# Four-layer block on 8 cores: experts' first products in f32 without a split, GpSimd's norm as product and addition, and late weights prepared in later steps

**Profiler page.** One profiled execution on the slowest core, in us unless ns is written; L12 is line 12 of the kernel. 1 busy time (PEld: TensorE's weight loads), 2 busy tenths in 40 slices (PEclk: granted clock), 3 DMA queues, 4 the chain that ended last, 5 costly groups with the idle time before them and its releaser, 6 DMA issues.

```text
span 206.0 us, 3541 instructions; the slowest of 8 cores (200.8 to 206.0 us)
## 1 busy us (share of the span) xinstructions
PE 171.3 (83%) x1098; PEld 148.0 (72%) x1098; DVE 145.0 (70%) x515; ACT 112.0 (54%) x334; POOL 75.3 (37%) x99
## 2 busy tenths in 40 slices
PE   4759499596985979999994579999799999998771
PEld 4617387396785979999993358978789976787660
DVE  6397838359882599597999996637797846386571
ACT  2233976558675758897945356673355563442310
POOL 2943604518809089246499800004100202000500
PEclk9957979999998799999999856999999999999996
DMA  4999999920089954900000000000000000000001
GB/s 124 293 336 323 359 180 165 253 92 0 3 197 307 282 207 150 297 16 3 0 5 0 0 0 0 2 3 0 0 2 3 0 0 3 0 0 0 3 2 51
DMA packets 6040, 18.85 MB, mean 91 GB/s; under 512 B 1725, under 2 KB 3462, under 8 KB 5254
## 3 DMA queue, kind: packets, MB, share of 16 engines
q0 software_dynamic: 2016, 10.75, 19.2%
q1 hardware_dynamic: 3862, 7.85, 13.0%
q10 hardware_dynamic: 144, 0.03, 0.1%
HBM read 20.46 MB, written 0.26 MB: 101 GB/s over the span
## 4 chain that ended last, share of the span: by engine, by line
PE 57%; DVE 18%; ACT 7%; POOL 5%; DMA 5%; issue 5%; SPq 0%; DVEq 0%; ACTq 0%; POOLq 0%
PE ps L694 7%; PE ps L1721 6%; PE ps L826 5%; DMA a_w_kx<-in_w_kx 5%; PE ps L799 5%; PE ps L785 4%; PE ps L1736 4%; DVE a_q_stats L518 4%; POOL a_q_norm L248 3%; PE ps L828 3%; PE ps L57 3%; PE ps L839 2%; DVE a_p L610 2%; ACT a_q_raw L346 2%; PE ps L703 2%
## 5 line engine op out<-in xcount | busy, mean ns | idle before, releaser
L1118 POOL TENSOR_TENSOR late_rstd<-late_mv,minus_half 128x1 f32<-128x1 f32 x6 | 3.6, 594 | 68.4 <-DVE late_mv L1389 68.4
L238 POOL TENSOR_TENSOR a_q_rstd<-a_q_var,minus_half 128x8 f32<-128x8 f32 x8 | 13.6, 1696 | 38.7 <-DVE a_q_var L522 38.7
L248 POOL TENSOR_SCALAR a_q_norm<-a_q_raw,a_q_stats,a_q_rstd 128x128 f32<-128x128 f32 x32 | 26.0, 823 | 0.8
L377 ACT ACTIVATE a_p<-ps,a_top 128x256 f32<-128x256 f32 x32 | 15.3, 479 | 20.1 <-DVE a_top L601 20.1
L799 PE MATMUL ps<-kT,a_qT 128*128 128x256 f32 x64 | 22.0, 429 | 4.3 <-ACT a_px L379 4.3
L600 DVE TENSOR_REDUCE a_top<-ps 128x1 f32<-128x256 f32 x32 | 13.4, 419 | 12.8 <-PE ps L800 12.3
L57 PE MATMUL ps<-ident 128*128 128x128 f32 x120 | 18.0, 306 | 2.6 <-POOL ident L256 2.6
L57 PEld LDWEIGHTS ps<-ident 128*128 128x128 f32 x120 | 17.0, 220 | 3.1 <-POOL ident L256 2.6
L694 PE MATMUL ps<-w_q,xs_q 128*128 128x256 f32 x128 | 18.4, 298 | 0.8 <-ACT a_q_raw L346 0.8
L694 PEld LDWEIGHTS ps<-w_q,xs_q 128*128 128x128 f32 x128 | 16.6, 199 | 3.3 <-issue 2.3
L1721 PE MATMUL ps<-w_q,xs_q 128*128 128x256 f32 x100 | 17.0, 295 | 1.3 <-issue 1.3
(11 more groups left out here) (246 smaller groups left out, 429.1 us busy)
## 6 DMA issues: line engine op xcount, KB each, us to landing
w_q<-in_w_q POOLq DMA_DIRECT2D x8, 512.0 KB, 17.4
late_up<-in_up SPq DMA_DIRECT2D x1, 2304.0 KB, 10.5
w_q<-in_up POOLq DMA_DIRECT2D x1, 2304.0 KB, 11.9
a_w_out<-in_w_out POOLq DMA_DIRECT2D x1, 2048.0 KB, 30.6
late_down<-in_down SPq DMA_DIRECT2D x1, 1152.0 KB, 13.7
a_w_k<-in_w_k POOLq DMA_DIRECT2D x2, 512.0 KB, 10.3
a_w_kx<-in_w_kx SPq DMA_DIRECT2D x1, 1024.0 KB, 10.7
a_w_v<-in_w_v POOLq DMA_DIRECT2D x2, 512.0 KB, 12.1
```

The source lines that it names most:

```text
L238: nc.gpsimd.tensor_tensor(q_rstd[:, s].rearrange("p t j -> p (t j)"), q_var[:, s].rearrange("p t j -> p (t j)"), minus_half[:, 0:4 * TT], ...
L248: last = nc.gpsimd.tensor_scalar(q_norm[:, s, 0, cols], q_raw[:, s, 0, cols], q_stats[:, s, 0, j, 1:2], q_rstd[:, s, 0, j:j + 1], ALU.subt ...
L377: nc.scalar.activation(p[:, s, t], ps[:, 2 + t, 0:S], ACT.Exp, bias=top[:, s, t, 0:1], accum_out=total[:, s, t, 0:1])
```

**Timings so far.**

- measured, median of 3: 208.47 us (208.38 to 208.59)
- profiled execution: 207.82 us; span 206.0 us on the slowest core (200.8 to 206.0)
- TensorE busy: 171.3 us, 83% of the span
- VectorE, ScalarE, GpSimd busy: 145.0, 112.0, 75.3 us
- GpSimd's norm, L248: 32 instructions, 26.0 us, 823 ns each
- experts' first products, L1721: 17.0 us for 100 of the f32r products
- shares of the chain that ended last: PE 57%, DVE 18%, ACT 7%, POOL 5%, DMA 5%, issue 5%

**Task.**

```python
# layer 0: attention over own rows and over the context, 16 heads of 128, 8 groups
q, qx = layer_norm(linear_fp8(ln(x)))          # each head of 128 normalised
core, xout = gqa(q, k, v), gqa(qx, kx, vx)     # softmax(q k^T / sqrt(128)) v
x = x + fp8(cat(core, xout) / smooth) @ wproj.T * scale
# layer 0: 8 routed experts (2 chosen) and a shared one
xf = ln(x)
scores = sigmoid(xf @ gate_w.T); sel = top_k(scores + expert_bias, 2)
rin = xf[tok] * score[tok]
h = silu(rin @ w1[e].T) * (rin @ w3[e].T)      # w1, w3: [128, 256]
routed = h @ w2[e].T                           # the same for the shared expert
x = x + routed + shared
# layer 1: attention with int8-rounded weights wq, wp, then adapters
x = x + (qdq(softmax(q k^T) v) @ qdq(wp).T + bp)
x = x + adapters(x)
```

**Patch.**

- The experts' first products take the f32 rows and the f32 weights as they are: 2 products in f32 a unit in place of 6 in f32r. Away with that are a second copy of the 2.3 MB of weights from memory (`up_highs_in`), GpSimd's nine subtractions (`up_lows`), and for the rows one ScalarE copy and one VectorE subtraction a tile.
- GpSimd's norm of a turn is x * rstd + shift in place of (x - mean) * rstd; VectorE makes the shift (128x4) once a turn, and GpSimd waits for it.
- VectorE rounds layer 1's weights in steps 14 and 15 in place of 10 and 11; what follows from them is later too (diagonals 16, own products 17, transposes 16, copies 17). In a step this work now stands ahead of the head's probabilities.
- The second half of the keys is made at place 5 in place of 4, and ScalarE copies a made turn ahead of the smoothing and the transposed probabilities.

```diff
-    MADE_AT = (-1, -1, -1, 1, 4, 6, 9, 13, 17)
+    MADE_AT = (-1, -1, -1, 1, 5, 6, 9, 13, 17)
...
-            pool.wait_ge(q_rstd_ready, TT * (m + 1))
+            pool.wait_ge(q_shift_ready, m + 1)
             wait(pool, qT_done, 2 * (m - 1))
             for j in range(4):
                 cols = slice(j * HD, (j + 1) * HD)
-                last = nc.gpsimd.tensor_scalar(q_norm[:, s, 0, cols], q_raw[:, s, 0, cols], q_stats[:, s, 0, j, 1:2],
-                                               q_rstd[:, s, 0, j:j + 1], ALU.subtract, ALU.mult)
+                last = nc.gpsimd.tensor_scalar(q_norm[:, s, 0, cols], q_raw[:, s, 0, cols], q_rstd[:, s, 0, j:j + 1],
+                                               q_shift[:, s, j:j + 1], ALU.mult, ALU.add)
...
+            for m in placed(MADE_AT, 2 * n):
+                turn_raw(m)
             for i in placed(WEIGHTED_AT, n):
                 over_smooth(i)
             if head(n):
                 probabilities_out(n)
-            for m in placed(MADE_AT, 2 * n):
-                turn_raw(m)
...
+        def turn_shifts(m):
+            s = m % 2
+            dve.wait_ge(q_rstd_ready, TT * m + 1)
+            if m:
+                wait(dve, q_norm0_ready, m - 2)
+            nc.vector.scalar_tensor_tensor(out=q_shift[:, s], in0=q_stats[:, s, 0, :, 1], scalar=-1.0,
+                                           in1=q_rstd[:, s, 0], op0=ALU.mult, op1=ALU.mult).then_inc(q_shift_ready, 1)
...
         tops(0)
+        turn_shifts(1)
+        turn_normalised(1)
         probabilities(0)
-        turn_normalised(1)
         values_out(1)
         for t in range(TT):
             turn_statistics(2, t)
         for n in range(LAST):
             if head(n + 1):
                 tops(n + 1)
+            if n == 0:
+                turn_shifts(2)
             for i in placed(WEIGHTED_AT, n - ROUNDED_LATER):
                 output_rounded(i)
             for m in placed(STATISTICS_AT, n):
                 for t in range(TT):
                     turn_statistics(m, t)
+            beside(n)
             if head(n + 1):
                 probabilities(n + 1)
+            for m in placed(STATISTICS_AT, n):
+                turn_shifts(m)
             for m in placed(NORM_AT, n):
                 turn_normalised(m)
-            beside(n)
...
-    HIGH_STEP, CONSTANTS_STEP, LOW_STEP = 4, 8, 10
-    WHOLE_STEPS, DIAGONAL_STEP, OWN_STEP, TRANSPOSE_STEP, COPY_STEP = (10, 11), 12, 13, NH - 2, NH
+    CONSTANTS_STEP = 8
+    WHOLE_STEPS, DIAGONAL_STEP, OWN_STEP, TRANSPOSE_STEP, COPY_STEP = (14, 15), 16, 17, NH, NH + 1
...
-            nc.gpsimd.tensor_tensor(up_low[i], up[:, i], up_high[i].bitcast(F32), ALU.subtract
-                                    ).then_inc(up_low_ready, 1)
...
-            nc.scalar.activation(zT_high[:, t], zT[:, t], ACT.Copy).then_inc(zT_high_ready, 1)
...
-            nc.vector.tensor_tensor(zT_low[:, t], zT[:, t], zT_high[:, t].bitcast(F32), ALU.subtract
-                                    ).then_inc(zT_low_ready, 1)
...
-            pe.wait_ge(zT_low_ready, t + 1)
-            if u == 0:
-
-                pe.wait_ge(up_high_ready, 16)
-            pe.wait_ge(up_low_ready, NE)
+            pe.wait_ge(zT_ready, t + 1)
...
-            parts = ((zT_high, up_high[e]), (zT_high, up_low[e]), (zT_low, up_high[e]))
             for kt in range(KT):
-                for n, (rows_part, up_part) in enumerate(parts):
-                    last = nc.tensor.matmul(ps[:, up_bank(u), 0:2 * HID], rows_part[:, t, kt], up_part[:, kt],
-                                            start=kt + n == 0, stop=kt + n == KT + len(parts) - 2)
+                last = nc.tensor.matmul(ps[:, up_bank(u), 0:2 * HID], zT[:, t, kt], up[:, e, kt], start=kt == 0,
+                                        stop=kt == KT - 1)
```

More of the change, by code:

```diff
@@ L72, in attention_layer0 @@
 def attention_layer0(nc, sem, sb, mid_sb, early_sb, ps, P, x, ctxT, w_q, xs_q, kT, v, ident, minus_half, x1_ready, out_done,
-                     early_free, queries_free):
+                     early_free):
     KEYS = G
     TURNS = (0, 1, 2, 3, KEYS, 4, 5, 6, 7)
-    MADE_AT = (-1, -1, -1, 1, 4, 6, 9, 13, 17)
+    MADE_AT = (-1, -1, -1, 1, 5, 6, 9, 13, 17)
     TURNED_AT = (-1, -1, 3, 7, 10, 12, 15, 19, 23)
@@ L129, in attention_layer0 @@
     q_rstd = sb("q_rstd", [128, 2, TT, 4])
-    q_shift = sb("q_shift", [128, 4])
+    q_shift = sb("q_shift", [128, 2, 4])
     kxT = sb("kxT", [128, G, SC])
@@ L353, in first_queries_normalised @@
                 last = nc.scalar.activation(q_norm[:, 0, 0, cols], ps_q[:, 0, cols], ACT.Identity,
-                                            scale=q_rstd[:, 0, 0, j:j + 1], bias=q_shift[:, j:j + 1])
+                                            scale=q_rstd[:, 0, 0, j:j + 1], bias=q_shift[:, 0, j:j + 1])
             last.then_inc(q_first_ready, 1)
@@ L645, in vector @@
         context_shifts()
-        first_query_shifts()
+        turn_shifts(0)
         key_statistics(0)
@@ L878, in attention_layer0, with row_tile_layers @@
     early_free.extend(((v_done, 4), (vx_done, 2), (kT_done, 2), (q_done, TT * (TURNS.index(KEYS) + 1))))
-    queries_free.extend((((q_done, TT * (TURNS.index(4) + 1)),), ((q_done, TT * len(TURNS)),)))
     return Programs(sync=sync, gpsimd=gpsimd, scalar=scalar, vector=vector, tensor=tensor)
-def row_tile_layers(nc, sem, sb, work_sb, ps, P, x1, x1_ready, ctxT, w_q, xs_q, kT, v, ident, minus_half, early_free,
-                    queries_free,                    out, out_stored):
+def row_tile_layers(nc, sem, sb, work_sb, ps, P, x1, x1_ready, ctxT, kT, v, ident, minus_half, early_free, out,
+                    out_stored):
     E, HID = 8, 128
@@ L922, in row_tile_layers @@
     zT, rowsT = (work_sb(name, [128, TT, KT, 128]) for name in ("zT", "rowsT"))
[L926 to L931, removed]
     up = sb("up", [128, NE, KT, 2 * HID])
@@ L1018, in row_tile_layers @@
         "wT_done wT_ready scales_done wp_scale_ready bq_over_ready k_blocks_ready v_blocks_ready order")
-    (m_var_ready, m_rstd_ready, z_ready, zT_done, zT_ready, logits_done, m_exp_ready, chosen_ready, up_high_ready,
-     up_low_ready, zT_high_ready, zT_low_ready, up_done, th_ready,
+    (m_var_ready, m_rstd_ready, z_ready, zT_done, zT_ready, logits_done, m_exp_ready, chosen_ready, up_done, th_ready,
      h_ready, hT_done, hT_ready, down_done, x2_ready) = semaphores(
-        "m_", "var_ready rstd_ready z_ready zT_done zT_ready logits_done exp_ready chosen_ready up_high_ready "
-        "up_low_ready zT_high_ready zT_low_ready up_done th_ready "
+        "m_", "var_ready rstd_ready z_ready zT_done zT_ready logits_done exp_ready chosen_ready "
+        "up_done th_ready "
         "h_ready hT_done hT_ready down_done x2_ready")
@@ L1128, in twice_kept @@
             nc.gpsimd.tensor_tensor(twice[:, t], x3[:, t], rows[:, t], ALU.add).then_inc(twice_ready, 1)
[L1130 to L1142, removed]
-            nc.gpsimd.tensor_tensor(up_low[i], up[:, i], up_high[i].bitcast(F32), ALU.subtract
-                                    ).then_inc(up_low_ready, 1)
         def beside(step):
-            if step == HIGH_STEP:
-                up_highs_in()
             if step == CONSTANTS_STEP:
@@ L1152, in beside @@
                 masks()
-            if 0 <= step - LOW_STEP < NE:
-                up_lows(step - LOW_STEP)
         def layers():
-            for i in range(NH + 3 - LOW_STEP, NE):
-                up_lows(i)
             for t in range(TT):
@@ L1193, in rows_out @@
                                  ).then_inc(zT_ready, 1)
-            act.wait_ge(zT_ready, t + 1)
-            nc.scalar.activation(zT_high[:, t], zT[:, t], ACT.Copy).then_inc(zT_high_ready, 1)
         def router_exponentials(t):
@@ L1403, in experts_statistics @@
             statistics(0, t, x1, m_var_ready)
-        def rows_low(t):
-            dve.wait_ge(zT_high_ready, t + 1)
-            nc.vector.tensor_tensor(zT_low[:, t], zT[:, t], zT_high[:, t].bitcast(F32), ALU.subtract
-                                    ).then_inc(zT_low_ready, 1)
         def router_scores(t):
@@ L1604, in layers @@
                 normalised(0, t, x1, z, m_rstd_ready, z_ready)
-            rows_low(0)
             router_scores(0)
@@ L1617, in layers @@
                     expert_weights(1)
-                if u == 4:
-                    rows_low(1)
                 if u == 5:
@@ L1921, in megakernel @@
         x1_ready, heads_out_done = sem("x1_ready"), sem("a0_out_done")
-        early_free, queries_free = [], []
+        early_free = []
         def sb(name, shape, dt=F32):
@@ L1934, in megakernel @@
             attention0 = attention_layer0(nc, sem, sb, mid_sb, early_sb, ps, P, x, ctxT, w_q, xs_q, kT, v, ident, minus_half,
-                                          x1_ready, heads_out_done, early_free, queries_free)
+                                          x1_ready, heads_out_done, early_free)
         def late_sb(name, shape, dt=F32):
@@ L1941, in work_sb @@
```

(4 more changed lines are left out.)

**Forecast.** GpSimd's subtractions slow VectorE in the late heads, and TensorE bounds the experts. Terms -9.5 + 1.5 + 2.9 - 1.2 - 0.7 = -7.0 us give 201.5 us, range 197.5 to 205.

**Outcome.** The edit saved 6.4% of the run time.

The kernel after takes 195.12 us (median of 4, 194.6 to 195.44) beside 208.43 us for the kernel before: ratio 0.9358, 95% interval 0.9335 to 0.9381, 13.3 us less.

A forecast was written before the change was run, and what follows sets the result against it.

The forecast's parts named there:

- heads 10 to 15: Scores of head 10 to those of head 15: 31.6 us falls to 22, a gain of about 9.5 us.
- the rounding of late weights in the last steps: Layer 1's weights rounded in steps 14 and 15, ahead of head 15's probabilities: charged 1.5 us.
- dearer expert products: Experts, TensorE-bound: two f32 products take 0.86 us against 0.70 for six f32r; +2.9 us over 18 units.
- a wait ahead of them: Before the experts' first unit: the 1.26 us wait while ScalarE and VectorE split rows goes nearly whole, -1.2 us.
- GpSimd's norm: Chain for turns 1 and 2, four instructions of about 0.82 us each: possibly quicker, extra VectorE hop, -0.7 us.
- the time left for the five heads: Heads 10 to 15: five at 3.6 us plus 0.9 for one turn's transposes, about 19; 22 us taken.
- The strongest case for a slower kernel: Heads wait on ScalarE and their round trip, only 3 us back; drain pays 3; about 210 us; slower 0.05.

**Why the forecast had the direction right and the size wrong.**

The forecast was 201.5 us and the kernel takes 195.1 us, 6.4 us less. Its sum was -9.5 us for heads 10 to 15, +1.5 for the rounding of late weights in the last steps, +2.9 for dearer expert products, -1.2 for a wait ahead of them, and -0.7 for GpSimd's norm.

**The main cause of the gain is the end of GpSimd's subtractions beside the heads; named right, sized 2 us short.** Between the scores of head 10 and those of head 15 the kernel before took 31.6 us and the kernel after takes 20.0 us. With the nine subtractions alone put back into the kernel after, that stretch took 26.2 us and the kernel 6.4 us more; VectorE's scalings took 1.16 to 1.25 us each, one per subtraction, in place of 0.24 to 0.35. With the rounding of layer 1's weights alone put back to its earlier steps it took 21.7 us and the kernel 1.5 us more; with both, 31.4 us and 10.7 us more. So the subtractions are the larger part, the rounding a small one, and some 3 us come only when both are there: the rounding is itself of the slowed kind (two instructions 2.66 us in place of 0.62), and TensorE, left waiting up to 3.3 us, runs at a mean granted clock of 0.83 over the stretch. How those 3 us divide between the two was not taken apart.

The step of the forecast that failed here is the time left for the five heads: it took 22 us, about 19 us of it as TensorE's own work and the rest for ScalarE and for waits. The stretch took 20.0 us, and TensorE was busy for 20.0 of 20.0 us. The own work was also counted a little short: five steps of 3.6 us and the transposes of two turns at 0.87 us each, where the forecast had one, make 19.7 us. So what was allowed for waits, some 3 us, was really about 0.3. The 31.6 us are those of the slowest core; six of the eight cores of the kernel before took 29.6 to 29.9 us, so by estimate some 2 of the 11.6 us are the longer time that the two slowest cores of this stretch spent at the lower clock (0.54 and 0.58 from 120 to 128 us, beside 0.74 to 0.89 on the others).

The Trainium skill, in "SBUF — State Buffer", section "Who interferes with whom", says that of GpSimd and a VectorE instruction in a two-port mode whichever issues first blocks the other for its whole instruction, and that on trn2 a `tensor_reduce` never contends. Beside the subtractions the trace agrees: scalings of 64 and of 256 columns both last about as long as one subtraction, while the reduction of 256 columns stays at 0.41 us. Beside GpSimd's own norm it does not: with four GpSimd instructions of 128x128 running, 3.40 us in all, VectorE's four scalings of 128x128 took 1.16 us, against 1.11 without them. There the measurement decides.

**The norm term was mis-sized: -0.7 us was taken, and putting the old form back costs 3.6 to 4.4 us.** With the old form of GpSimd's norm alone put back into the kernel after, the time rose by 3.8 us by the medians and 4.4 by the ratios; in the profiled executions it rose by 2.6 us, 2.4 of it ahead of head 10. Two parts make it up. The instruction itself is faster by 41% (485 ns in place of 823 for 128x128), so four of them in the chain of turn 1 end 1.2 us sooner. And with the shorter wait TensorE's clock does not fall where the next products stand: from 38 to 44 us the granted clock is 0.72 to 0.74 on four cores with the old form, 0.72 to 0.75 on five cores of the kernel before, and 1.00 on all eight cores in each of the four kernels that have the new form. Two of the four cores fall once more from 50 to 56 us (0.77 and 0.72). Those two and a third reach head 10 at 83.9 to 84.7 us, counted from the first context key product, the fourth at 81.6; the three cores with no fall from 38 us to head 10 need 80.5 to 80.8. The kernel's time is that of the slowest core, so a fall that some cores take is paid whole. The kernel after is not free of falls: six of its eight cores have 0.86 from 66 to 78 us, but they reach head 10 at 79.5 to 81.3 us, the two without at 79.9 and 80.3, so by estimate a fall there costs at most 1.4 us. The forecast priced only the instruction, and put at nothing what the wait does to TensorE. Why a core takes the fall and its neighbour does not, with the same program, stays open.

The reordered steps and the missing second copy of 2.3 MB were not tried alone. The sums leave little for them in the kernel's time: with subtractions and rounding both put back it was still 2.6 us faster than the kernel before, and the norm's 4.4 us less the 1.5 us that the experts cost make 2.9. On the core that reaches head 10 last they leave under 1 us (85.5 us before, 84.7 with the old norm, 81.3 after). The median cores differ more, 84.2 us before, 81.8 with the old norm and 80.2 after, so on these some 2.4 us belong to something else than the norm. Whether the reordering or the missing copy has a part in that is open.

**The charge of 1.5 us for the rounding in the last steps was wrong.** From the scores of head 15 to the context products it is 11.9 us before and 11.8 us after. VectorE's 1.6 us of rounding stands ahead of head 15's probabilities, but TensorE transposes and multiplies head 14 meanwhile (116.3 to 119.0 us, with one gap of 0.17 us); with the rounding moved back out of this stretch it still took 12.0 us.

**The experts were right.** A unit's two f32 products take 0.87 us in place of 0.70 for six products of split parts, and the whole stretch from the first expert product to the filler after the experts grew from 27.9 to 30.8 us, +2.9 as forecast. The stretch ahead of the first unit, from the context products on, shrank by 1.4 us, against 1.2 forecast. By these stages (no run tried it alone) this part of the change makes the kernel slower by 1.5 us; it pays because it does away with the subtractions.

By the stages of the two profiled executions the misses are 2.1 us in the heads, 1.5 us in the last steps, 1.7 us ahead of head 10, where the norm's term belongs (2.4 us gained, 0.7 forecast), and 0.2 us before the experts, 5.5 us in all. The rest of the 6.4 us is that these two executions are 12.4 us apart and the medians 13.3. The strongest case for a slower kernel, that only 3 us come back in the heads because ScalarE bounds them, did not come about: ScalarE was busy for 17.2 of the 20 us, TensorE for all.

**What to carry to other kernels.**

When instructions of one kind on VectorE take several times their usual length, and all the same length whatever their size, look for a GpSimd instruction of that length beside them: work there that seems free is paid for in VectorE's queue, and taking it away can be worth more than the dearer products that it saved (here 6.4 us with the subtractions alone put back, against 1.5 us in the experts). If rows show that one engine could be full once a block is gone, count its own work in full, every turn of it, and take that as the likeliest floor (19.7 us counted, 20.0 measured); give doubts to the range. Price a shorter wait of TensorE by its clock too, and on every core, since the slowest one sets the time.

**What the runs showed of the hardware.**

- GpSimd's `tensor_scalar` on 128x128 f32 with two scalars per partition takes 823 ns as subtraction and product and 485 ns as product and addition; with the old form in the otherwise new kernel it was 851 ns. That edit changed only the two operations and the scalars they take.
- The same norm on VectorE, four instructions of 128x128, took 1.11 us with no norm on GpSimd beside it, 1.16 us beside GpSimd's norm, and 4.97 us beside GpSimd's subtractions of 128x512. So GpSimd's subtractions hold VectorE back here, and its `tensor_scalar` does not. From the kernel before:

```profile
35.33 3.40 POOL L248 TENSOR_SCALAR a_q_norm<-a_q_raw,a_q_stats,a_q_rstd 128x128 f32<-128x128 f32 x4
...
36.21 1.16 DVE L592 TENSOR_SCALAR a_q_norm<-a_q_raw,a_q_stats,a_q_rstd 128x128 f32<-128x128 f32 x4
...
73.74 1.11 DVE L592 TENSOR_SCALAR a_q_norm<-a_q_raw,a_q_stats,a_q_rstd 128x128 f32<-128x128 f32 x4
```

- One program on eight cores can differ by 4 us within 84 us by where and how often TensorE's clock falls: with the old form of the norm, core 0 had 1.00 throughout from 38 us to head 10 and took 80.8 us, core 4 had 0.72 from 38 to 44 us and 0.77 from 50 to 56 us and took 84.7. In the kernel after, where six cores fell between 66 and 78 us, all eight took 79.5 to 81.3 us.
